# A six-layer macaron transformer on one core: routing logits taken token tile by token tile, one statistics chain for three token groups, and PE's down projection between gate and up

## The chip, the cores and the metric

The kernel runs on one core of a Trainium2 chip. The metric is the device time of the whole program in microseconds (us). Engines are named as the profile names them: PE is TensorE's matmul side and PEld its weight loads, DVE is VectorE, ACT is ScalarE, POOL is GpSimd, SP is SyncE, which issues DMAs.

## The reference, cut to what matters

2048 tokens of 128 features pass through six layers in fp32, each of them added to its own input after a layer norm without weights:

```python
x = x + 0.5 * L0_ffn(layernorm(x))    # F0a: 8 experts, hidden 512, top 2
x = x + L0_attn(layernorm(x))         # A0: 16 heads of 8, causal
x = x + 0.5 * L0_ffn(layernorm(x))    # F0b
x = x + 0.5 * L1_ffn(layernorm(x))    # F1a: 16 experts of 128, top 8, and one shared expert
x = x + L1_attn(layernorm(x))         # A1: one head of 128, full attention
x = x + 0.5 * L1_ffn(layernorm(x))    # F1b
```

```python
# F1: a gated MLP for each expert, weighted by the router
scores = sigmoid(x @ gate_w.T)
combine = the scores of the top 8 of scores + expert_bias, over their sum, * 2.826
y = sum over e of combine[e] * (silu(x @ w_gate[e]) * (x @ w_up[e])) @ w_down[e]
y = y + (silu(x @ shared_gate) * (x @ shared_up)) @ shared_down
# F0: softmax(x @ w_gate.T), top 2, sum of cw[e] * (gelu(x @ W1[e] + b1[e]) @ W2[e] + b2[e])
```

Every expert is computed for every token; those that a token did not choose have the weight 0.

## The kernel before, in words

The kernel is written straight onto the engines: each engine has its own program, and semaphores order them. Tokens go in four groups of 512 (`GROUPS`, `GW`), each of four tiles of 128 (`GT`). Products are made in three passes (`split3`, lines 457 to 461): both operands are split into a high and a low fp32r part, and high x high, high x low and low x high are summed in PSUM. So each fp32 tile that PE is to read first needs a high part (a copy on ACT) and a low part (a subtraction on DVE).

**A prelude** (lines 397 to 614) prepares a group for an expert layer, spread over the group before it by generators. DVE makes the layer norm's statistics (`bn_stats` and `bn_aggr` for four tiles), takes the inverse root in 12 small dependent instructions on the tile `nt` (lines 410 to 427), and normalises into `xn` (line 435). PE transposes `xn` (line 446), ACT and DVE split the result into `xT_hi` and `xT_lo` (lines 451, 455). Then come the routing logits: PE multiplies the gate, each column of it repeated up to 128 columns, with the 512 tokens (three matmuls of 512 columns), ACT copies the result to `lgT` (line 470), PE transposes it back in four pieces (line 475), and from there ACT and DVE make the expert weights `cwpad` (lines 545 to 579 in F1: one Exp on ACT with a table load before and after it, nine steps on DVE). PE transposes `cwpad` (line 535), DVE copies it to `cwT` (line 540), and SP stores it in DRAM and loads it back, spread over all partitions, as `cwb`. All of this uses PSUM bank 7, so each step waits for the one before.

**F0** (lines 713 to 789): per expert 12 matmuls for the four hidden chunks, Gelu and the high part on ACT, the low part `h_lo` on DVE (line 744), and, one expert later, 12 matmuls down.

**F1** (lines 859 to 946): 17 experts per group. Per expert e PE does gate (3 matmuls), up (3), and the down projection of expert e-4 (3); ACT does Silu (`sg`, line 905) and `hs_hi` of e-1 (line 888); POOL multiplies `sg` with the expert's weight (`sgw`, line 843); DVE multiplies `sgw` with up's PSUM bank (`hs`, line 946), and subtracts for `hs_lo` (line 919). Gate has two PSUM banks, up three: up of expert e waits until `hs` of e-3 is done. In PE's loop the order is

```python
split3(pe, ps[:, e % 2, :], M1[:, e, 0, 0, :], ...)            # gate
wait(pe, hs_done, k - 1 if e < 2 else k - 2)
split3(pe, ps[:, UP_BANKS[e % 3], :], M1[:, e, 0, 1, :], ...)   # up
f1_pe_down(pe, v, e - DOWN_LAG)                                 # down of e-4
go_on(prelude, PE_STEPS[g].get(e, 0))                           # a step of the next group's prelude
```

Where a prelude's steps stand among the experts is written by hand: `PE_STEPS`, `ACT_STEPS` and `DVE_STEPS` (lines 618 to 623) name the expert at which each engine takes its next steps; DVE has three places per expert: ahead of `hs_lo` of e-1, between it and `hs` of e, and behind `hs`. In the third and last place the next group's statistics are begun too (`NEXT_DVE`). F0 has such a table in `f0_dve` (line 770). In A0, whose order is a sorted list of steps, the first prelude of F0b is set in as the steps P0 to P4; in A1 the first prelude of F1b runs in the last two of its eight units, and units 1 to 5 are a loop (`eng.Fori`, line 1730).

## Time and profile before

| what | value |
|---|---|
| time, median of 3 runs | 1585.54 us (1584.01 to 1588.66) |
| the profiled execution's own time | 1583.94 us |
| its span, first to last instruction | 1581.8 us, 21577 instructions |
| busy, of the span | PE 90%, PEld 64%, DVE 72%, ACT 60%, POOL 26% |
| mean granted TensorE clock | 0.952 of 2.4 GHz |

How to read it: the busy time of PE is that of matmuls whose ends are modelled and which overlap, so PE counts as busy while a row of matmuls runs, at full or at half clock; what PE loses is seen in its waits, and in the granted clock. The layers follow each other: F0a to about 237 us, A0 to 807, F0b to 1009, F1a to 1203, A1 to 1388, F1b to the end.

### The profile page before, as it was taken

What the parts mean: (1) busy time and instruction counts of PE and PEld (TensorE: products, weight loads), DVE (VectorE), ACT (ScalarE), POOL (GpSimd) and SP (SyncE); (2) the same over time, 40 slices, a digit from 0 to 9 for tenths busy, and PEclk for the clock granted to TensorE, in tenths of its full rate; (3) what the DMA queues carried; (4) which work ended last, traced back from release to release, by engine and by line L of the source; (5) the groups of instructions that cost most, each with busy time, mean ns of one, the idle gap of its engine ahead of it and who ended that gap; (6) DMA issues with size and microseconds to landing.
All of it is one profiled execution on the core that took longest, in us unless ns stands there. A gap on an engine that the chain in (4) does not pass through costs nothing.

```text
span 1581.8 us, 21577 instructions
## 1 busy us (share of the span) xinstructions
...
## 2 busy tenths in 40 slices
...
DMA packets 23944, 67.99 MB, mean 43 GB/s; under 512 B 2592, under 2 KB 13088, under 8 KB 19552
## 3 DMA queue, kind: packets, MB, share of 16 engines
...
q8 instruction: 53, 0.87, 0.2%
...
## 4 chain that ended last, share of the span: by engine, by line
PE 64%; DVE 20%; ACT 7%; issue 6%; POOL 2%; DMA 0%; DVEq 0%; ACTq 0%; POOLq 0%
PE ps L459 11%; PE ps L460 10%; PE ps L461 10%; PE ps L1186 9%; PE ps L1204 8%; PE ps L1167 8%; DVE hs L946 4%; ACT hs_hi L888 3%; DVE hs_lo L919 2%; DVE h_lo L744 2%; DVE xn L435 1%; PE ps L1597 1%; ACT prob L1289 1%; DVE ps L1314 1%; DVE mx L1317 1%
## 5 line engine op out<-in xcount | busy, mean ns | idle before, releaser
L1289 ACT ACTIVATE prob<-ps 128x512 f32<-128x512 f32 (+3 forms) x640 | 300.0, 538 | 131.0 <-PE ps L1204 128.3
L1317 DVE TENSOR_REDUCE mx<-ps 128x1 f32<-128x384 f32 (+2 forms) x384 | 220.0, 602 | 64.1 <-PE ps L1186 64.0
L1186 PE MATMUL ps<-kT_m,qT_m 128*128 128x512 f32 (+3 forms) x640 | 220.0, 425 | 5.5 <-POOL qT_m L1388 1.9
L733 ACT ACTIVATE h<-ps,b1T 128x512 f32<-128x512 f32 x256 | 165.9, 683 | 73.4 <-PE ps L461 43.0
L1186 PEld LDWEIGHTS ps<-kT_m,qT_m 128*128 128x128 f32 x640 | 116.8, 198 | 126.8 <-DVE mx L1317 58.2
L744 DVE TENSOR_TENSOR h_lo<-h,h_hi 128x1024 fp32r<-128x1024 f32 x128 | 159.4, 1251 | 39.6 <-ACT h_hi L738 39.1
L919 DVE TENSOR_TENSOR hs_lo<-hs,hs_hi 128x512 fp32r<-128x512 f32 x136 | 123.9, 911 | 82.0 <-ACT hs_hi L888 81.0
L1314 DVE CUSTOM_DVE_ANT_0 ps<-ps,maskw 128x512 f32<-128x512 f32 (+3 forms) x256 | 155.9, 625 | 36.7 <-PE ps L1186 36.3
L843 POOL TENSOR_TENSOR sgw<-sg,cwb1a 128x512 f32<-128x512 f32 x64 | 85.2, 1332 | 305.4 <-ACT sg L905 287.5
L888 ACT ACTIVATE hs_hi<-hs 128x512 fp32r<-128x512 f32 x136 | 85.7, 630 | 120.1 <-DVE hs L946 120.0
L1167 PE MATMUL ps<-prob,vq 128*32 128x512 f32 (+3 forms) x1280 | 150.1, 541 | 1.4 <-POOL prob L1378 1.2
L738 ACT ACTIVATE h_hi<-h 128x1024 fp32r<-128x1024 f32 x128 | 135.8, 1061 | 4.1
L1204 PE MATMUL ps<-qT_b,xT_hi 128*128 128x512 f32 (+3 forms) x384 | 122.4, 391 | 3.9 <-ACT prob L1289 3.5
L905 ACT ACTIVATE sg<-ps 128x512 f32<-128x512 f32 x136 | 80.7, 593 | 69.3 <-PE ps L461 65.8
L459 PE MATMUL ps<-xT_hi,M 128*128 128x512 f32 x272 | 115.8, 426 | 6.5 <-DVE hs L946 5.5
L459 PE MATMUL ps<-h_hi,W 128*128 128x512 f32 x256 | 103.7, 405 | 12.4 <-DVE h_lo L744 12.3
L461 PE MATMUL ps<-xT_hi,M 128*128 128x512 f32 x272 | 111.5, 410 | 0.0
L460 PE MATMUL ps<-xT_lo,M 128*128 128x512 f32 x272 | 111.5, 410 | 0.0
L459 PE MATMUL ps<-xT_hi,W 128*128 128x512 f32 x256 | 108.0, 422 | 0.8 <-DVE x L1342 0.8
L843 POOL TENSOR_TENSOR sgw<-sg,cwb1b 128x512 f32<-128x512 f32 x64 | 84.7, 1327 | 84.5 <-ACT sg L905 74.8
L460 PE MATMUL ps<-xT_lo,W 128*128 128x512 f32 x256 | 102.8, 401 | 0.0
L461 PE MATMUL ps<-xT_hi,W 128*128 128x512 f32 x256 | 102.6, 401 | 0.0
...
## 6 DMA issues: line engine op xcount, KB each, us to landing
...
```

What stands on the lines that cost most here:

```text
L459: nc.tensor.matmul(o, w_hi, m_hi, start=start, stop=False)
L460: nc.tensor.matmul(o, w_hi, m_lo, start=False, stop=False)
L461: return nc.tensor.matmul(o, w_lo, m_hi, start=False, stop=stop)
L733: nc.scalar.activation(h[:, c, :], ps[:, c, :], ACT.Gelu, bias=b1T[:, e * CH + c:e * CH + c + 1]).then_inc(h_done, 1)
L744: nc.vector.tensor_tensor(h_lo[:, slot:slot + 2, :], h[:, 2 * pair:2 * pair + 2, :], h_hi[:, slot:slot + 2, :], ALU.subtract).then_inc(h_l ...
L843: nc.gpsimd.tensor_tensor(sgw[:, j % 2, :], sg[:, (j + 1) % 3, :], cwb1[q % 2][:, j % CW1, :], ALU.mult).then_inc(sgw_done, 1)
L1167: last = nc.tensor.matmul(ps[32 * hd:32 * hd + 32, 7, jd * P:], vq[:, kt, 9 * hd:9 * hd + 32], prob[:, (u % 2) * 4 + hd, jd * P:], start=k ...
L1186: nc.tensor.matmul(o, qT_m[:, g % 2, hd, t * P:(t + 1) * P], kT_m[:, k0:k1], start=True, stop=True).then_inc(mx_ps, 1)
L1204: nc.tensor.matmul(ps[:, 4 + i % 3, jd * P:], keys, queries[:, jd * P:], start=True, stop=True).then_inc(s0_ps, 1)
L1289: nc.scalar.activation(prob[:, (u % 2) * 4 + hd, jd * P:], ps[:, 4 + i % 3, jd * P:], ACT.Exp, scale=SCALE0).then_inc(exp0_done, 1)
L1314: nc.vector.tensor_tensor_reduce(out=ps[:, bank, 0:w], in0=ps[:, bank, 0:w], in1=maskw[:, GW - w:], scale=1.0, scalar=NEG, op0=ALU.add, op ...
L1317: nc.vector.tensor_reduce(out=mx0[:, g % 2, t, hd, c:c + 1], in_=ps[:, bank, 0:w], axis=AX.X, op=ALU.max).then_inc(mx_done, 1)
```

## The change

It does five things. The routing logits are made with the tokens as weights and the gate as the moving operand, so they arrive with tokens on partitions: per tile of 128 tokens three matmuls of 8 (F0) or 16 (F1) columns, 12 for a group, in place of three of 512; ACT's copy to `lgT` and PE's four transposes behind it are gone, and with them one step of each prelude on PE and on ACT. The statistics of groups 1 to 3 of an expert layer are made together while group 0 runs: 12 `bn_stats`, 12 `bn_aggr`, and one inverse-root chain on 12 columns in place of three on 4. In F1, PE does gate, then down of e-4, then up. In F1, ACT instead of DVE copies `cwT` for groups 1 to 3. In A1 units 1 to 5 are written out instead of looped. The tables of steps are new. "Inner" preludes are those of groups 1 to 3.

```diff
+        def batch_dve_stats(dve, n, layer, xsem, xcount):
+            wait(dve, xsem, xcount)
+            base = layer * LNB
+            m = (GROUPS - 1) * GT
+            for t in range(m):
+                nc.vector.bn_stats(bst[:, t, :], x[:, GT + t:GT + t + 1, :]).then_inc(lnb_step, 1)
...
+            for t in range(m):
+                nc.vector.bn_aggr(mv[:, t, :], bst[:, t, :]).then_inc(lnb_step, 1)
...
+            yield from inverse_root(dve, lnb_step, base + 2 * m, v, y, a, b, mv[:, :, 1])
...
         def pre_pe_logits(pe, n, g, kind, bank=7):
             pe.wait_ge(xT_done, n + 1)
-            split3(pe, ps[:, bank, :], gate_hi[kind][:], gate_lo[kind][:], xT_hi[:, ds(g * GW, GW)], xT_lo[:, ds(g * GW, GW)]).then_inc(lgT_ps, 1)
-        def pre_act_logits(act, r, bank=7, lg=lgT):
-            nc.scalar.activation(lg[:], ps[:, bank, :], ACT.Copy).then_inc(lgT_done, 1)
-        def pre_pe_route(pe, r, bank=7, lg=lgT):
-                last = nc.tensor.transpose(ps[:, bank, t * P:(t + 1) * P], lg[:, t * P:(t + 1) * P], identf[:])
+            for t in range(GT):
+                w = slice(g * GW + t * P, g * GW + (t + 1) * P)
+                last = split3(pe, ps[:, bank, t * e:(t + 1) * e], xT_hi[:, w], xT_lo[:, w], gate_hi[kind][:], gate_lo[kind][:])
             last.then_inc(lg_ps, 1)
...
+        def pre_act_cw(act, r, g):
+            act.wait_ge(cw_ps, r + 1)
+            nc.scalar.activation(cwT[:, g, :], ps[:, 7, :], ACT.Copy).then_inc(cwT_done, 1)
...
-        PE_STEPS = ({6: 1, 8: 1, 10: 1, 13: 1}, {0: 1, 3: 1, 6: 1, 10: 1}, {0: 1, 3: 1, 6: 1, 10: 1}, {6: 1, 8: 1, 10: 1, 13: 1})
-        ACT_STEPS = ({7: 1, 9: 1, 11: 1}, {1: 1, 4: 1, 7: 1}, {1: 1, 4: 1, 7: 1}, {7: 1, 9: 1, 11: 1})
-        EARLY_DVE = {0: (2, 2, 1), 1: (2, 2, 1), 2: (1, 1, 1), 3: (1, 1, 0), 7: (0, 0, 1), 11: (0, 2, 2), 12: (2, 2, 1), 14: (0, 0, 1)}
-        NEXT_DVE = {12: (1, 1, 1), 13: (1, 1, 1), 14: (1, 1, 1), 15: (1, 1, 1), 16: (1, 1, 1)}
-        LATE_DVE = {1: (0, 0, 1), 7: (0, 1, 2), 8: (1, 1, 1), 9: (1, 1, 1), 11: (0, 0, 1)}
-        DVE_STEPS = (EARLY_DVE, LATE_DVE, LATE_DVE, EARLY_DVE)
+        PE_STEPS = ({6: 1, 9: 1, 13: 1}, {0: 1, 3: 1, 11: 1}, {0: 1, 3: 1, 11: 1}, {5: 1})
+        ACT_STEPS = ({7: 1, 11: 1, 14: 1}, {1: 1, 5: 1, 12: 1}, {1: 1, 5: 1, 12: 1}, {6: 1})
+        DVE_STEPS = ({0: (2, 2, 2), 1: (2, 2, 2), 2: (2, 2, 2), 3: (1, 0, 0), 7: (0, 0, 1), 11: (1, 1, 2), 12: (1, 2, 2)},
+                     {1: (0, 0, 1), 6: (0, 1, 1), 7: (1, 1, 1), 8: (1, 1, 1), 9: (1, 0, 0)},
+                     {1: (0, 0, 1), 6: (0, 1, 1), 7: (1, 1, 1), 8: (1, 1, 1), 9: (1, 0, 0)},
+                     {0: (1, 1, 1), 1: (1, 1, 1), 2: (1, 1, 1), 3: (1, 1, 1), 4: (1, 1, 1), 7: (0, 0, 1), 9: (1, 1, 1), 10: (1, 1, 1), 11: (1, 1, 1), 12: (1, 1, 1), 13: (1, 1, 1)})
+        NEXT_DVE = {15: (0, 0, 1)}
...
+        F0_FIRST = ((3, 3, 3, 3), (3, 3, 1, 0), (0, 0, 0, 1), (0, 0, 0, 2), (0, 0, 0, 1), (2, 2, 1, 1), (0, 0, 0, 1), (0, 0, 0, 0))
+        F0_INNER = ((1, 0, 0, 0), (0, 0, 0, 0), (0, 0, 0, 1), (0, 0, 0, 2), (0, 0, 0, 1), (2, 2, 1, 1), (0, 0, 0, 1), (0, 0, 0, 0))
+        F0_LAST = ((2, 2, 2, 3), (3, 3, 0, 0), (0, 0, 0, 1), (0, 0, 0, 0), (0, 0, 1, 2), (2, 2, 1, 1), (0, 0, 0, 1), (0, 0, 0, 0))
...
-                steps = ((2, 2, 2, 3), (3, 3, 0, 0), (0, 0, 0, 1), (0, 0, 0, 0), (0, 0, 0, 2), (0, 0, 3, 4), (0, 0, 0, 1), (0, 0, 0, 0))[e]
+                steps = (F0_FIRST, F0_INNER, F0_INNER, F0_LAST)[g][e]
...
                 split3(pe, ps[:, e % 2, :], M1[:, e, 0, 0, :], M1[:, e, 1, 0, :], m_hi, m_lo).then_inc(g1_ps, 1)
-                wait(pe, hs_done, k - 1 if e < 2 else k - 2)
-                split3(pe, ps[:, UP_BANKS[e % 3], :], M1[:, e, 0, 1, :], M1[:, e, 1, 1, :], m_hi, m_lo).then_inc(u1_ps, 1)
                 if e >= DOWN_LAG:
                     f1_pe_down(pe, v, e - DOWN_LAG)
                 elif not first:
                     f1_pe_down(pe, v - 1, E1S - DOWN_LAG + e)
+                wait(pe, hs_done, k - 1 if e < 2 else k - 2)
+                split3(pe, ps[:, UP_BANKS[e % 3], :], M1[:, e, 0, 1, :], M1[:, e, 1, 1, :], m_hi, m_lo).then_inc(u1_ps, 1)
...
+                if e == 0:
+                    pe.wait_ge(cwT_done, r + 1)
...
         def a1_units(eng, unit, prelude):
-            with eng.Fori(1, UNITS - 2) as r:
+            for r in range(1, UNITS - 2):
                 unit(eng, r, False, False)
```

In A0 the step P3 is gone, and P2's logits are followed by the softmax at once; the last group's table in F1 holds, in F1a, the steps that begin A1.

The instructions' order shows the change at three places. First PE in F1a, one expert of group 1. `M1` holds the experts' weights; the wait for `silu_done` stands before gate, that for `hs_done` before up, that for `hs_lo_done` before down. Before:

```order
L459 MATMUL ps<-xT_hi,M1 128x512 [waits silu_done]
L460 MATMUL ps<-xT_lo,M1 128x512
L461 MATMUL ps<-xT_hi,M1 128x512
L459 MATMUL ps<-xT_hi,M1 128x512 [waits hs_done]
L460 MATMUL ps<-xT_lo,M1 128x512
L461 MATMUL ps<-xT_hi,M1 128x512
L459 MATMUL ps<-hs_hi,M1 128x512 [waits hs_lo_done]
L460 MATMUL ps<-hs_lo,M1 128x512
L461 MATMUL ps<-hs_hi,M1 128x512
```

And now:

```order
L483 MATMUL ps<-xT_hi,M1 128x512 [waits silu_done]
L484 MATMUL ps<-xT_lo,M1 128x512
L485 MATMUL ps<-xT_hi,M1 128x512
L483 MATMUL ps<-hs_hi,M1 128x512 [waits hs_lo_done]
L484 MATMUL ps<-hs_lo,M1 128x512
L485 MATMUL ps<-hs_hi,M1 128x512
L483 MATMUL ps<-xT_hi,M1 128x512 [waits hs_done]
L484 MATMUL ps<-xT_lo,M1 128x512
L485 MATMUL ps<-xT_hi,M1 128x512
```

Down has changed places with up; nothing else of an expert has.

Second, PE in the same group where it makes the logits of group 2 (`gate1` is the gate of F1), up to the next expert's gate. Before, all of the logits' matmuls:

```order
L459 MATMUL ps<-xT_hi,gate1_hi 128x512 [waits xT_done]
L460 MATMUL ps<-xT_lo,gate1_hi 128x512
L461 MATMUL ps<-xT_hi,gate1_lo 128x512
L459 MATMUL ps<-xT_hi,M1 128x512 [waits silu_done]
L460 MATMUL ps<-xT_lo,M1 128x512
L461 MATMUL ps<-xT_hi,M1 128x512
```

Now, the last three of the twelve, which have 16 columns each, up to the same gate:

```order
L483 MATMUL ps<-gate1_hi,xT_hi 128x16
L484 MATMUL ps<-gate1_lo,xT_hi 128x16
L485 MATMUL ps<-gate1_hi,xT_lo 128x16
L483 MATMUL ps<-xT_hi,M1 128x512 [waits silu_done]
L484 MATMUL ps<-xT_lo,M1 128x512
L485 MATMUL ps<-xT_hi,M1 128x512
```

The operands have changed sides, and the four transposes of `lgT` that stood three experts further on are gone.

Third, DVE at the start of F1a, from the last residual of F0b to the first `hs_lo`; `bst`, `mv` and `nt` are the statistics, and `hs` is the first expert's product. Before:

```order
L764 SCALAR_TENSOR_TENSOR x<-ps,x 128x512 [waits y0t_ps]
L402 BN_STATS bst<-x 128x6 [waits x_done]
L402 BN_STATS bst<-x 128x6 x3
L406 BN_AGGR mv<-bst 128x2 [waits ln_step]
L406 BN_AGGR mv<-bst 128x2 x3
L410 TENSOR_SCALAR nt<-mv 128x4 [waits ln_step]
L414 TENSOR_SCALAR nt<-nt 128x4 [waits ln_step]
L946 TENSOR_TENSOR hs<-sg,ps 128x512 [waits silu_done,u1_ps]
L417 TENSOR_SCALAR nt<-nt 128x4 [waits ln_step]
L421 TENSOR_TENSOR nt<-nt 128x4 [waits ln_step]
L424 SCALAR_TENSOR_TENSOR nt<-nt 128x4 [waits ln_step]
L919 TENSOR_TENSOR hs_lo<-hs,hs_hi 128x512 [waits hs_hi_done]
```

And now:

```order
L796 SCALAR_TENSOR_TENSOR x<-ps,x 128x512 [waits y0t_ps]
L438 BN_STATS bst<-x 128x6 [waits x_done]
L438 BN_STATS bst<-x 128x6 x11
L444 BN_AGGR mv<-bst 128x2 [waits ln_step,lnb_step]
L444 BN_AGGR mv<-bst 128x2 x3
L984 TENSOR_TENSOR hs<-sg,ps 128x512 [waits silu_done,u1_ps]
L444 BN_AGGR mv<-bst 128x2 x8
L399 TENSOR_SCALAR nt<-mv 128x12 [waits lnb_step]
L402 TENSOR_SCALAR nt<-nt 128x12 [waits lnb_step]
L957 TENSOR_TENSOR hs_lo<-hs,hs_hi 128x512 [waits hs_hi_done]
L405 TENSOR_SCALAR nt<-nt 128x12 [waits lnb_step]
L409 TENSOR_TENSOR nt<-nt 128x12 [waits lnb_step]
```

Ahead of the first `hs` stand 12 `bn_stats` and 4 `bn_aggr` where 4, 4 and two small steps stood, and 8 more `bn_aggr` stand behind it; the small steps have 12 columns.

## Rows read from the trace of the kernel before

**Rows 1.** The page's chain that ended last, by engine.

```profile
PE 64%; DVE 20%; ACT 7%; issue 6%; POOL 2%; DMA 0%; DVEq 0%; ACTq 0%; POOLq 0%
```

**Rows 2.** Windows F0b and F1a: stretch, length, busy per engine (instructions), PEclk, DMA share, GB/s.

```profile
807.00:1003.00 196.00, 190.00 (x829) 151.11 (x830) 150.43 (x304) 164.82 (x213) 35.62 (x34) 0.98 0.18 63
1009.00:1203.00 194.00, 164.12 (x682) 127.63 (x683) 151.33 (x328) 93.54 (x156) 86.79 (x66) 0.94 0.23 85
```

**Rows 3.** PE's waits from 1009 us to the end: total us, times, longest.

```profile
PE ps L535 <- DVE cwpad L579: 31.6, 6, 7.1
...
PE ps L446 <- DVE xn L435: 5.5, 4, 1.5
...
PE ps L459 <- ACT yT L893: 2.3, 1, 2.3
```

**Rows 4.** PE's timeline, F1a, group 1: start, length, line, tiles [idle before].

```profile
1091.66 0.66 PE L535 MATMUL ps<-identf,cwpad 128*128 128x128 f32 x4 [4.09 <-DVE cwpad L579]
1092.08 0.48 PE L459 MATMUL ps<-xT_hi,M 128*128 128x512 f32 x1
```

**Rows 5.** PE's timeline, F1b, group 0.

```profile
1429.76 1.11 PE L535 MATMUL ps<-identf,cwpad 128*128 128x128 f32 x4 [6.75 <-DVE cwpad L579]
```

**Rows 6.** Windows of PE alone behind two such waits: stretch, length, busy, PEclk.

```profile
1091.66:1096.66 5.00, 5.00 (x17) 0.66 0.01 2
1138.37:1144.37 6.00, 6.00 (x17) 0.53 0.01 3
```

**Rows 7.** Timeline, F1a, group 0: DVE and ACT, one turn of the experts' chain.

```profile
1026.37 0.68 DVE L946 TENSOR_TENSOR hs<-sgw,ps 128x512 f32<-128x512 f32 x1
...
1027.08 0.64 ACT L888 ACTIVATE hs_hi<-hs 128x512 fp32r<-128x512 f32 x1 [0.87 <-DVE hs L946]
...
1027.75 0.69 DVE L919 TENSOR_TENSOR hs_lo<-hs,hs_hi 128x512 fp32r<-128x512 f32 x1 [0.70 <-ACT hs_hi L888]
...
1028.36 0.68 DVE L946 TENSOR_TENSOR hs<-sgw,ps 128x512 f32<-128x512 f32 x1
```

**Rows 8.** Timeline, F1a, group 2: PE's down between up and the next gate, POOL's `sgw`.

```profile
1117.18 0.40 PE L460 MATMUL ps<-hs_lo,M 128*128 128x512 f32 x1
...
1117.21 1.31 POOL L843 TENSOR_TENSOR sgw<-sg,cwb1a 128x512 f32<-128x512 f32 x1 [0.80 <-ACT sg L905]
1117.41 0.40 PE L461 MATMUL ps<-hs_hi,M 128*128 128x512 f32 x1
```

**Rows 9.** ACT's timeline, F1a, group 1: the tables that the router's Exp loads.

```profile
1078.62 1.28 ACT L547 ACT_TABLE_LOAD   x1
...
1080.15 1.28 ACT L905 ACT_TABLE_LOAD   x1
```

**Rows 10.** PE's timeline, F1a, group 0: the logits wait.

```profile
1031.93 0.80 PE L459 MATMUL ps<-xT_hi,gate_hi 128*128 128x512 f32 x1 [2.51 <-DVE xT_lo L455]
```

**Rows 11.** PE's timeline, F0a and A0: matmuls with a narrow operand.

```profile
66.83 0.61 PE L979 MATMUL ps<-a0up,a0raw 64*128 64x12 f32 x4
67.30 0.36 PE L982 MATMUL ps<-a0up,a0raw 64*128 64x8 f32 x2
...
798.01 0.43 PE L1167 MATMUL ps<-prob,vq 128*32 128x128 f32 x8 [0.50 <-POOL prob L1378]
```

**Rows 12.** DVE's timeline, start of F1a: statistics of four tiles.

```profile
1010.50 0.87 DVE L402 BATCH_NORM_STATS2 bst<-x 128x6 f32<-128x128 f32 x4
1011.52 0.38 DVE L406 BATCH_NORM_AGGREGATE mv<-bst 128x2 f32<-128x6 f32 x4
```

**Rows 13.** PE's timeline, F0a, group 0.

```profile
44.61 0.80 PE L459 MATMUL ps<-h_hi,W 128*128 128x512 f32 x1 [5.14 <-DVE h_lo L744]
```

**Rows 14.** PE's timeline, A1, where one turn of the loop ends.

```profile
1265.01 0.28 PE L461 MATMUL ps<-a1w_hi,o_lo 128*128 128x128 f32 x1
1265.32 1.25 PE L1597 MATMUL ps<-identf,prob 128*128 128x128 f32 x8
```

More of the change, by code:

```diff
@@ L106, in program @@
         graw = sb("graw", [P, E0 + E1])
-        gate_hi = [sb(f"gate{i}_hi", [P, P], F32R) for i in range(2)]
-        gate_lo = [sb(f"gate{i}_lo", [P, P], F32R) for i in range(2)]
+        gate_hi = [sb(f"gate{i}_hi", [P, e], F32R) for i, e in enumerate((E0, E1))]
+        gate_lo = [sb(f"gate{i}_lo", [P, e], F32R) for i, e in enumerate((E0, E1))]
         r_ex = sb("r_ex", [P, GT, E1])
@@ L694, in f0_pe_back, with f0_pe @@
             last.then_inc(y0t_ps, 1)
-        def f0_pe(pe, g, u, n, first, split, prelude, weights=None):
+        def f0_pe(pe, g, u, n, r, first, split, prelude, weights=None):
             pe.wait_ge(xT_done, n + 1)
@@ L857, in f1_pe_back, with f1_pe @@
             last.then_inc(y1t_ps, 1)
-        def f1_pe(pe, g, v, n, first, split, prelude):
+        def f1_pe(pe, g, v, n, r, first, split, prelude):
             pe.wait_ge(xT_done, n + 1)
```

146 lines of the change are left out of this document (78 added, 68 removed).

## The prediction

> **What bounds the kernel now.** I read the chain of waits first: PE holds 64% of it, DVE 20%, ACT 7% [rows 1], so a change counts where it shortens PE's work or the waits in it. Next the windows by layer, which show two regimes [rows 2]. In F0b PE is busy 190.00 of 196 us at a granted clock of .98: nothing but fewer PE instructions can help there. In F1a it is busy 164.12 of 194 us at .94: there PE waits, and part of its busy time runs at half clock. PE's waits from F1a on say for what [rows 3]: 31.6 us in six waits for the router's weights `cwpad` (the longest 7.1), 5.5 us for `xn`, 2.3 us for `yT`. A `cwpad` wait stands in PE's own order in mid-group: four transposes of .42 us in all, behind an idle of 4.09 us [rows 4], or 6.75 us in group 0 of F1b [rows 5]. Two stretches right behind such waits show a clock of .66 over 5 us and .53 over 6 us with PE busy throughout [rows 6]: a wait is paid twice.
>
> F1's second limit is near. Per expert PE has nine matmuls at a cadence of .23 us [rows 8], 2.09 us with rounding of the cadence; the loop `hs` (DVE), `hs_hi` (ACT), `hs_lo` (DVE) turns in 1.99 us [rows 7]. When DVE or ACT falls behind, it regains only .10 us per expert. In group 0 of F1 and of F0a, DVE is late already: PE waits 5.14 us there for `h_lo` [rows 13].
>
> **The gains, term by term.**
> - a) The four `cwpad` waits of groups 1 and 2 of both F1 layers: 31.6 - 7.1 - 6.75 = 17.7 us (two group-0 waits taken off). With logits that need no copy and no transposes back, ACT's Exp stands at expert 5 instead of 7 (4.2 us), DVE's last step is in its first place of expert 9 and not its third (nearly one turn of 1.99), and PE asks at expert 11 instead of 10 (2.1). Each margin exceeds none of the longest waits alone, but together some 8 us stand against 17.7 / 4 = 4.4 us. I take all 17.7.
> - b) The half clock behind these four: (1 - .66) x 5 = 1.7 and (1 - .53) x 6 = 2.8 us [rows 6], mean 2.25, four times 9.0.
> - c) The group-0 waits of 7.1 and 6.75 remain, since the order there gives the chain no such margin: its two table loads of 1.28 us [rows 9] still stand in it. With a copy and a transpose step fewer and the steps of the shared statistics out of its way I take 1.5 off each: 3.0.
> - d) PE's wait of 2.51 us for `xT_lo` ahead of the logits [rows 10], one expert later in the layer's new table (9 for 8), falls to about 1; the same in F1b: 3.0, and with it two spells of half clock at the smaller price of b, 3.4. Together 6.4.
> - e) The `xn` waits, 5.5 us, fall away: the inverse root of groups 1 to 3 is long done when their normalisation stands.
> - f) The wait for `yT`, 2.3 us [rows 3], came with DVE full of the next layer's statistics at the group's end; these now stand one per place. With one spell of 1.7: 4.0.
> - g) A1's loop: at its turn PE takes .31 us where its step is .11 [rows 14], five turns: 1.0.
>
> Sum of gains: 17.7 + 9.0 + 3.0 + 6.4 + 5.5 + 4.0 + 1.0 = 46.6 us.
>
> **The costs.**
> - h) Statistics moved forward. Ahead of an expert layer's first products DVE gets 8 more `bn_stats` and 8 more `bn_aggr`; four take .87 and .38 us [rows 12], so 1.74 + .76 = 2.5 us per layer. F0a, where DVE is late [rows 13], pays all of it; the other three layers between 0 (hidden ahead of the first `hs_lo`) and 2.5, taken as 1.25. 2.5 + 3 x 1.25 = 6.3; bounds 2.5 and 10.0. The inverse root itself has as many small instructions, of 12 columns for 4, and there is one for three: no price.
> - i) Logits on PE. Off: three wide matmuls and four transposes, .69 + .42 [rows 4, 8] = 1.11 us. New: twelve matmuls with 128-column weights and 8 or 16 moving columns. The nearest row is one with 12 moving columns: four start in 67.30 - 66.83 = .47 us, .118 each [rows 11], so 12 cost 1.41, +.30 per prelude. The lower end is the matmul with 32-column weights, .43 / 8 = .054 [rows 11], so .65, -.46. I take .118, whose weights are new each time as here. It counts where PE has nothing to spare: six inner preludes of F0 and, now that a is gone, two of F1: 8 x .30 = 2.4; bounds -3.7 and 2.4.
> - j) A wait behind the one removed. `up` of expert e asks for `hs` of e-3. While PE waited for `cwpad`, DVE and ACT caught up; now they don't. Per group ACT has extra work of 2 x 1.28 for tables and two copies (`xT_hi`, and now `cwT`) of .64 like `hs_hi` [rows 7, 9]: 3.84 us; 17 experts regain 17 x .10 = 1.7. What is left, 2.14, PE waits at `up`: four groups, 8.6. Bounds: 0, if the three banks of `up` take it up, and 17.7, if all of a returns.
>
> Sum of costs: 17.3.
>
> **Down ahead of up by itself** I cost at nothing. It makes `up` end where down did, .70 us later, 1117.41 + .40 = 1117.81, while POOL's `sgw`, which `hs` also needs, ends at 1117.21 + 1.31 = 1118.52 [rows 8]. `sgw` covers it with .71 us to spare; and PE asks for `hs` .70 us later, which is slack for j. Without that cover see the third rival. ACT's new wait for PE's transposes ahead of `cwT` (expert 12, transposes at 11) would hold up `sg` and `hs_hi` behind it; PE runs ahead of ACT, so I cost the wait at nothing. SP's store and load of `cwb` move with `cwT`: from expert 11 to the group's end 6 x 2.09 = 12.5 us are left, 2.1 fewer; were that too little, POOL's first `sgw` would be late. The logits' copy that ACT loses in 16 preludes is beside PE's work.
>
> **The sum.** -46.6 + 17.3 = -29.3 us. The profiled execution took 1583.94 us (span 1581.8, and 2.1 around it), so it would take 1554.6; the median of the runs is 1.6 above it: **1556.2 us**, the forecast. By the bounds of h to j with the gains kept, about 1546 to 1566.
>
> A rule on the small matmuls: the row with 12 moving columns gives .118 us for each [rows 11]. The Trainium skill (TensorE: Matmul & The Clock Gate, Back-to-back issue gap) puts a matmul of 1 to 64 columns at about 60 cycles or 25 ns apart. By that, as an estimate, the twelve would cost .30 us and the sum would be some 9 us lower, against +2.4 by the row; that a row here shows the .118 behind new weights speaks against using it.
>
> **The rivals.**
> - The stalls come back. The wait of j returns half of a and b, (17.7 + 9.0) / 2 = 13.4 us: **1569.6**. For it: the two limits differ by .10 us an expert [rows 7, 8]. Against it: PE asks later, and up has three banks.
> - PE is the bound in F1 as well. The slack holds (no j, -8.6), and the earlier order clears the group-0 waits too (7.1 + 6.75 - 3.0 = 10.9, and two spells of 2.25): 1556.2 - 8.6 - 10.9 - 4.5 = **1532**. For it: F0b shows PE packed at .98 [rows 2]. Against it: both table loads stay in that chain.
> - Slower: `up` behind down sets the end of `hs`. From the gate's end, `sgw` ends 2.09 us later in [rows 8] (1117.81 - 6 x .23 = 1116.43), `up` now 1.38 later. At half clock six matmuls take 2.8 us and pass 2.09. If PE then no longer leads, each turn of the loop waits for it and stays at half clock's side: .70 us for each of 4 x 17 x 2 = 136 experts, 95 us: **1651**. It decides once `up`'s end passes `sgw`'s. Against it: .71 us of margin at full clock.
> - The small matmuls are cheap, .054 us as in the 32-column row [rows 11]: 8 x .76 = 6.1 less, **1550**. The skill's figure above would point this way.
> - It does not do what it says: the chain to `cwpad` hangs on ACT's Exp behind `sg` and the tables, not on the logits, and a and b stay: 1556.2 + 26.7 = **1583**, no change. Against it: Exp itself stands two experts earlier.
>
> **How the numbers follow.** Forecast .50, stalls back .22, PE the bound .14, cheap matmuls .06, slower .04, no change .04. The range reaches from 1532 (PE the bound) to 1576, the first rival with h and some of j at their upper ends; outside lie the two last cases and the tails. The likeliest case's own range is 1546 to 1566. About .3% (4.8 us) is what a measurement can tell from no change; faster by more than that is the sum of the first four cases, .92; the same .04; slower .04.
>
> **What would show it.** Right: two `cwpad` waits of about 5 us instead of six with 31.6; no `xn` wait; PEclk of F1a up from .94 to about .97, and F1a's span from 194 to some 176 us; PE's waits at `up` for `hs` of about 2 us per group; the wait for `h_lo` in F0a up from 5.1 to about 7.6; narrow matmuls .118 apart; `hs` released by `sgw`, not by `up`. Wrong: long waits of `up` for `hs` (the first rival), `hs` released by `up` (the third), `cwpad` waits still six (the last), or F0b longer than 196 us by more than 1.

## The result and the profile after

The changed kernel takes 1538.89 us (median of 4 runs, 1535.45 to 1544.43); the kernel before, beside it on the same chip, 1585.84 (4 runs). The ratio is 0.9706, 95% interval 0.9673 to 0.9738. The forecast was 1556.2 with a range of 1532 to 1576, so the time lies in the range, but 17 us below the forecast: 47 us were gained where 29 were expected. The profiled execution took 1535.45 us, its span is 1533.3, which is 48.5 us less than before.

The chain that ended last, by engine, of the kernel after, against [rows 1]:

```profile
PE 68%; DVE 17%; ACT 7%; issue 6%; POOL 2%; DMA 0%; DVEq 0%; ACTq 0%; POOLq 0%; SPq 0%
```

Windows of the kernel after, with the columns of [rows 2]: as long a stretch of F0b, the whole of F1a from F0b's last residual addition on DVE's line `x` to its own last, and the stretch from the addition of F1a's group 0 to that of group 1. An addition stands some 20 us behind the next group's first gate, so this last stretch holds about half of group 1 and half of group 2.

```profile
804.00:1000.00 196.00, 191.87 (x856) 153.44 (x855) 147.55 (x281) 162.81 (x209) 34.53 (x33) 0.98 0.18 64
1004.95:1177.05 172.10, 159.49 (x696) 124.94 (x695) 136.49 (x318) 91.55 (x156) 87.67 (x66) 0.98 0.26 94
1071.51:1110.68 39.17, 38.61 (x178) 31.03 (x177) 29.16 (x61) 23.28 (x40) 21.80 (x17) 1.00 0.31 109
```

And the windows of the kernel before, for the same F1a and the same stretch between two additions:

```profile
1009.77:1206.11 196.34, 166.46 (x694) 129.27 (x692) 153.85 (x344) 94.62 (x158) 86.02 (x66) 0.94 0.23 83
1080.30:1127.00 46.70, 40.71 (x174) 31.60 (x173) 38.22 (x82) 24.03 (x41) 21.39 (x16) 0.96 0.25 91
```

The stretch of F0b hardly moved: PE was packed and still is. The stretch between two additions in F1a went from 46.70 to 39.17 us; PE is idle in .56 of it, and its clock is 1.00 throughout. There PE is the bound. All of F1a went from 196.3 to 172.1, 24 us less, where the forecast looked for 18 less (from 194 to some 176).

PE's waits in the kernel after, from 1004 us to the end, as [rows 3] before (total us, times, longest):

```profile
PE ps L552 <- DVE cwpad L600: 9.2, 2, 5.3
PE ps L483 <- DVE xT_lo L479: 9.0, 6, 4.8
...
PE ps L483 <- ACT sg L943: 3.1, 8, 0.6
...
PE ps L483 <- DVE hs L984: 2.3, 4, 0.8
PE ps L483 <- ACT yT L931: 2.0, 2, 1.1
...
PE ps L470 <- DVE xn L459: 1.3, 1, 1.3
```

Six waits for `cwpad` have become two, 31.6 us have become 9.2; `xn` went from 5.5 to 1.3. The four waits of the middle groups (1 and 2) are gone because their chain is earlier. In group 1 of F1a, before, these are PE's first gate, ACT's Exp and DVE's last step (PE's transposes behind them are in [rows 4]):

```profile
1060.44 0.40 PE L459 MATMUL ps<-xT_hi,M 128*128 128x512 f32 x1
...
1079.91 0.22 ACT L547 ACTIVATE r_ex<-ps 128x64 f32<-128x64 f32 x1
...
1090.86 0.75 DVE L579 SCALAR_TENSOR_TENSOR cwpad<-r_ex,r_s 128x64 f32<-128x64 f32 x1
```

And after, with PE's transposes:

```profile
1051.09 0.39 PE L483 MATMUL ps<-xT_hi,M 128*128 128x512 f32 x1
...
1064.66 0.23 ACT L568 ACTIVATE r_ex<-ps 128x64 f32<-128x64 f32 x1
...
1076.71 0.56 DVE L600 SCALAR_TENSOR_TENSOR cwpad<-r_ex,r_s 128x64 f32<-128x64 f32 x1
...
1078.50 0.60 PE L552 MATMUL ps<-identf,cwpad 128*128 128x128 f32 x4
```

Counted from the group's first gate, Exp starts at 13.6 us instead of 19.5, and `cwpad` is done at 26.2 instead of 31.2. PE asks for it at 27.4 us; before, it asked at 27.1 (the start of the transposes less their idle of 4.09) and got it 4.1 us later. Its request stands one expert later in the table, yet comes no later in time: PE's waits and wide matmuls ahead of it are fewer.

The two `cwpad` waits that are left are those of group 0. PE's timeline of the kernel after shows both, and the half clock behind the first:

```profile
1043.01 1.11 PE L552 MATMUL ps<-identf,cwpad 128*128 128x128 f32 x4 [3.88 <-DVE cwpad L600]
1043.78 0.78 PE L483 MATMUL ps<-xT_hi,M 128*128 128x512 f32 x1
...
1397.98 1.11 PE L552 MATMUL ps<-identf,cwpad 128*128 128x128 f32 x4 [5.27 <-DVE cwpad L600]
```

Where did the 48.5 us come from? By layer, 45.5 lie in the two F1 layers; F0a and F0b are 2.6 shorter each (F0a within what its opening varies by, see below), A1 is 1.8 longer. PE's busy time on the page fell from 1430.7 to 1414.8 us, so 15.9 are busy time and the other 32.6 are idle time. The number of PE's instructions rose from 7100 to 7180, so the busy time is mostly clock: of the three-pass products' matmuls of 512 columns, 160 take over .55 us instead of .4 before and 89 after; each occupies about .2 us more, some 14 us. This split is that of one execution of each kernel: the profiles of e1 and e3 below, with the same middle groups, have 1420.4 and 1421.0 us of busy time.

### The profile page after: what moved, and what is told of

Same layout as the page of the kernel before. It is cut to its first block, busy times and chain, and to the rows that moved or that the text cites. A ratio compares the mean times of both kernels' runs of the same rounds, so it can differ in the third digit from the quotient of the medians.

```text
span 1533.3 us, 21371 instructions
## 1 busy us (share of the span) xinstructions
PE 1414.8 (92%) x7180; PEld 1010.3 (66%) x7180; DVE 1103.4 (72%) x2583; ACT 944.4 (62%) x1635; POOL 418.6 (27%) x536
## 4 chain that ended last, share of the span: by engine, by line
PE 68%; DVE 17%; ACT 7%; issue 6%; POOL 2%; DMA 0%; DVEq 0%; ACTq 0%; POOLq 0%; SPq 0%
PE ps L483 12%; PE ps L485 12%; PE ps L484 12%; PE ps L1223 9%; PE ps L1241 9%; PE ps L1204 9%; DVE hs L984 3%; ACT hs_hi L926 3%; DVE hs_lo L957 2%; PE ps L1631 1%; ACT prob L1324 1%; DVE ps L1347 1%; DVE h_lo L776 1%; DVE xn L459 1%; DVE mx L1350 1%
## 5 line engine op out<-in xcount | busy, mean ns | idle before, releaser
L957 DVE TENSOR_TENSOR hs_lo<-hs,hs_hi 128x512 fp32r<-128x512 f32 x136 | 113.3, 833 | 75.3 <-ACT hs_hi L926 74.4
L483 PE MATMUL ps<-xT_hi,M 128*128 128x512 f32 x272 | 111.8, 411 | 5.5 <-ACT sg L943 3.1
L485 PE MATMUL ps<-xT_hi,M 128*128 128x512 f32 x272 | 108.2, 398 | 0.0
L484 PE MATMUL ps<-xT_lo,M 128*128 128x512 f32 x272 | 107.9, 397 | 0.0
L485 PE MATMUL ps<-xT_hi,W 128*128 128x512 f32 x256 | 102.5, 400 | 0.0
L484 PE MATMUL ps<-h_lo,W 128*128 128x512 f32 x256 | 100.1, 391 | 0.0
```

Source lines behind the costliest of these rows:

```text
L483: nc.tensor.matmul(o, w_hi, m_hi, start=start, stop=False)
L484: nc.tensor.matmul(o, w_hi, m_lo, start=False, stop=False)
L485: return nc.tensor.matmul(o, w_lo, m_hi, start=False, stop=stop)
```

## The experiments

In the middle groups of the two F1 layers PE is the bound after the change and was not before. One table, from the profile of each kernel, therefore serves all of them, in us: the length of F1a from the last residual of F0b to its own last one, and of F1b from A1's last residual to its own; then, for both layers together, the length of the groups 0 and of the four middle groups, each from PE's first gate of the group to its first gate of the next.

| kernel | F1a | F1b | sum | groups 0 | middle groups | median of the runs |
|---|---|---|---|---|---|---|
| before | 196.3 | 188.0 | 384.3 | 102.4 | 188.7 | 1585.8 |
| after | 172.1 | 166.7 | 338.8 | 92.6 | 156.2 | 1538.9 |
| e1, up first | 171.6 | 167.3 | 338.9 | 94.1 | 156.3 | 1539.3 |
| e2, late route | 186.1 | 179.1 | 365.2 | 92.7 | 182.4 | 1566.2 |
| e3, F0 statistics apart | 172.0 | 167.0 | 339.0 | 92.8 | 156.2 | 1540.4 |
| e4, logits alone | 198.5 | 190.2 | 388.7 | 105.8 | 189.8 | 1590.1 |
| e5, order alone | 197.4 | 188.8 | 386.1 | 102.4 | 189.3 | 1584.1 |
| e6, four copies | 175.1 | 169.9 | 345.0 | 92.7 | 162.4 | 1548.2 |
| e7, ten copies | 182.0 | 176.7 | 358.7 | 93.8 | 173.7 | 1559.7 |
| e8, transposes at 15 | 169.9 | 165.7 | 335.6 | 86.9 | 158.8 | 1536.5 |
| e9, F1 statistics apart | 175.6 | 170.4 | 345.9 | 92.4 | 163.6 | 1546.9 |
| e10, place alone | 187.7 | 180.3 | 368.0 | 102.5 | 172.6 | 1567.1 |
| e11, group 0 spread | 168.4 | 162.8 | 331.2 | 83.7 | 157.5 | 1534.4 |

The medians outside F1 carry a few us that are no part of an edit: the first group of F0a took from 110.7 to 115.0 us in the profiles of the changed kernel and its variants. The lengths in F1 are the finer measure, those of the middle groups above all.

**e1, up first.** The changed kernel with the old order of PE in F1.

```diff
+                wait(pe, hs_done, k - 1 if e < 2 else k - 2)
+                split3(pe, ps[:, UP_BANKS[e % 3], :], M1[:, e, 0, 1, :], ...)
                 if e >= DOWN_LAG:
                     f1_pe_down(pe, v, e - DOWN_LAG)
...
-                wait(pe, hs_done, k - 1 if e < 2 else k - 2)
-                split3(pe, ps[:, UP_BANKS[e % 3], :], M1[:, e, 0, 1, :], ...)
```

> The changed kernel with PE's old order in F1 (gate, up, down of e-4); all else as changed. Theory A (slack): in the middle groups of F1 the changed kernel has hs of e done about 1.75 us before up of e+3 is issued; up first takes .70 of that, so nothing waits there, and only the first and last groups may lose: 0 to +4 us on 1538.9, 1539 to 1543. Theory B (the order is what keeps the forecast's term j away): PE waits for hs again, about 2 us in each of the four middle groups: 1547 or more. Third rival of the prediction in reverse (up behind down costs something): faster than 1537.

1539.25 us; F1 338.8 to 338.9. PE's waits for `hs` rise from 2.3 to 5.3 us in this kernel,

```profile
PE ps L483 <- DVE hs L984: 5.3, 6, 1.5
```

and the middle groups take 156.3 us for 156.2. The 1.5 more in the groups 0 are about what the half clock behind F1b's `cwpad` wait of 5.27 us differs by, 11 slow matmuls for 4. Theory A holds: the order earns nothing here.

**e5, order alone.** The kernel before with the new order, the same edit the other way.

> The kernel before with PE's new order alone in F1 (gate, down of e-4, up). Theory A (neither down nor up is waited for where PE leads): 0, within 3 us of 1583 to 1585. Theory B (the later up saves waits for hs, 5.5 us in five places): -3 to -6 us. Third rival of the prediction (hs then waits for up at half clock): slower, by 5 us or more.

1584.07 us; ratio to before 1.0005, 0.9987 to 1.0022. Nothing again, neither way, and the third rival of the prediction, 95 us, is gone: `up` behind down does not set the end of `hs`. The headline of the change is the part without effect.

**e2, late route.** The changed kernel with the routing of the middle groups of F1 at the old places.

```diff
-        PE_STEPS = ({6: 1, 9: 1, 13: 1}, {0: 1, 3: 1, 11: 1}, {0: 1, 3: 1, 11: 1}, {5: 1})
-        ACT_STEPS = ({7: 1, 11: 1, 14: 1}, {1: 1, 5: 1, 12: 1}, {1: 1, 5: 1, 12: 1}, {6: 1})
+        PE_STEPS = ({6: 1, 9: 1, 13: 1}, {0: 1, 3: 1, 10: 1}, {0: 1, 3: 1, 10: 1}, {5: 1})
+        ACT_STEPS = ({7: 1, 11: 1, 14: 1}, {1: 1, 7: 1, 11: 1}, {1: 1, 7: 1, 11: 1}, {6: 1})
...
-                     {1: (0, 0, 1), 6: (0, 1, 1), 7: (1, 1, 1), 8: (1, 1, 1), 9: (1, 0, 0)},
+                     {1: (0, 0, 1), 7: (0, 1, 2), 8: (1, 1, 1), 9: (1, 1, 1)},
```

> The changed kernel with the routing steps of the middle groups of F1 at the old places: ACT's Exp at expert 7 for 5, DVE's chain one expert later and ending in expert 9's third place, PE's transposes of cwpad at expert 10 for 11, ACT's copy at 11 for 12. Theory A (terms a and b of the forecast come from these places): the four waits for cwpad return with the half clock behind them, +20 to +27 us: 1559 to 1566. Theory B (shared statistics and new logits made the chain short wherever it stands): at most +5 us, below 1544.

1566.24 us, 27.3 more, and 26.4 in F1, of which 26.2 in the middle groups; the waits are back:

```profile
PE ps L552 <- DVE cwpad L600: 27.8, 6, 6.1
```

Terms a and b, 26.7 us, are these places, those of the chain's steps and of PE's request together, with the half clock that follows (150 slow matmuls for 89).

**e10, place alone.** The kernel before, PE's transposes of `cwpad`, and DVE's copy behind them, two experts later in the middle groups, and nothing else.

```diff
-        PE_STEPS = ({6: 1, 8: 1, 10: 1, 13: 1}, {0: 1, 3: 1, 6: 1, 10: 1}, {0: 1, 3: 1, 6: 1, 10: 1}, {6: 1, 8: 1, 10: 1, 13: 1})
+        PE_STEPS = ({6: 1, 8: 1, 10: 1, 13: 1}, {0: 1, 3: 1, 6: 1, 12: 1}, {0: 1, 3: 1, 6: 1, 12: 1}, {6: 1, 8: 1, 10: 1, 13: 1})
...
-        LATE_DVE = {1: (0, 0, 1), 7: (0, 1, 2), 8: (1, 1, 1), 9: (1, 1, 1), 11: (0, 0, 1)}
+        LATE_DVE = {1: (0, 0, 1), 7: (0, 1, 2), 8: (1, 1, 1), 9: (1, 1, 1), 13: (0, 0, 1)}
```

> The kernel before with one thing moved: in the middle groups of F1, PE's transposes of cwpad at expert 12 for 10, and DVE's copy of cwT at 13 for 11. The chain that makes cwpad, the wide logits and the separate statistics stay. Theory A (terms a and b are a matter of where PE asks): PE asks 4.2 us later where it waited 4.4 on average, so -17 to -27 us: 1558 to 1568. Theory B (the chain of ACT and DVE is behind anyhow, and as in the run with cwpad at 15 the wait only moves to the gate's wait for sg): -4 to -12 us, 1573 to 1581.

1567.05 us, 17.1 less, the near edge of theory A: two lines of the table bring over a third of the whole gain, with the old logits, and 16.1 of it in the middle groups. Their four waits for `cwpad` are gone; but a part of the stall only moved. The waits of this kernel from 1005 us on:

```profile
PE ps L535 <- DVE cwpad L579: 13.5, 2, 7.1
...
PE ps L459 <- DVE hs L946: 10.2, 9, 2.1
PE ps L459 <- ACT sg L905: 5.1, 3, 2.2
PE ps L446 <- DVE xn L435: 4.3, 4, 1.5
```

`hs` had 5.5 before, and `sg` under 1. PE now leads up to the point where DVE and ACT are late. The middle groups take 172.6 us together, against 156.2 after the full change; that difference came only with the change's other parts.

**e4, logits alone.** The kernel before with the new logits, every other step of F1 where it was; the two steps that fall away are empty (in A0 the logits stand two blocks later and the routing follows them at once, as in the change).

```diff
-            split3(pe, ps[:, bank, :], gate_hi[kind][:], gate_lo[kind][:], xT_hi[:, ds(g * GW, GW)], xT_lo[:, ds(g * GW, GW)]).then_inc(lgT_ps, 1)
+            for t in range(GT):
+                last = split3(pe, ps[:, bank, t * e:(t + 1) * e], xT_hi[:, w], xT_lo[:, w], gate_hi[kind][:], gate_lo[kind][:])
+            last.then_inc(lg_ps, 1)
...
-            pre_pe_route(pe, r)
             yield
```

> The kernel before with the new logits alone: twelve narrow matmuls, no copy to lgT, no transposes back; every other step at its old place (the two removed steps are empty). Theory A (in F1 the places of Exp and of the cwpad transposes decide): the four middle waits for cwpad stay, only the starts gain, 2 to 12 us: 1574 to 1584. Theory B (the logits themselves shorten the chain): 20 us or more, 1566 or less.

1590.13 us, ratio 1.0036 (1.0023 to 1.0049): slower, which neither theory expected. The `cwpad` waits stay, as A said (30.2 us of 31.6 in the row below): with ACT's and DVE's steps at their old experts the chain is not earlier for having two steps fewer. In group 1 of F1a Exp starts 20.1 us behind the group's first gate, where it was 19.5.

```profile
PE ps L528 <- DVE cwpad L572: 30.2, 6, 6.9
```

What grew is the half clock: 184 slow matmuls for 160, which at .2 each is 5 us, the size of the loss. Ten of the 24 stand behind the six `cwpad` waits. PE's timeline of this kernel behind the group-0 wait of F1a shows one such spell:

```profile
1054.30 1.12 PE L528 MATMUL ps<-identf,cwpad 128*128 128x128 f32 x4 [6.89 <-DVE cwpad L572]
1055.07 0.78 PE L459 MATMUL ps<-xT_hi,M 128*128 128x512 f32 x1
...
1058.63 0.63 PE L461 MATMUL ps<-hs_hi,M 128*128 128x512 f32 x1
1059.05 0.59 PE L459 MATMUL ps<-xT_hi,M 128*128 128x512 f32 x1
1059.48 0.40 PE L460 MATMUL ps<-xT_lo,M 128*128 128x512 f32 x1
```

Full speed returns 5.2 us after the wait's end; in the kernel before, behind a wait of 7.13 at the same place, the matmul at 1055.31 is the first at full speed, 3.0 us after the end at 1052.27. Of the six spells five are longer and one is shorter (61 slow matmuls for 51). But the spell behind one and the same wait differs between kernels as well: behind 5.27 us in group 0 of F1b stand 4 slow matmuls in the changed kernel and 11 in e1. That the narrow logits lengthen the spells is therefore not shown; why this kernel is slower is open.

**e3, F0 statistics apart.** The changed kernel with one statistics chain per group in F0, at the old places.

```diff
-                    preludes = [inner_dve(dve, n + g + 1, ..., r // GROUPS, *loaded) for g in range(GROUPS - 1)]
+                    preludes = [inner_dve(dve, n + g + 1, ..., r // GROUPS - 2, *loaded) if k else prelude_dve(...) for g in range(GROUPS - 1)]
...
-                steps = (F0_FIRST, F0_INNER, F0_INNER, F0_LAST)[g][e]
+                steps = F0_LAST[e] if g == 3 else ((2, 2, 2, 3), (3, 3, 0, 0), (0, 0, 0, 1), (0, 0, 0, 2), (0, 0, 0, 1), (2, 2, 1, 1), ...)[e]
```

> The changed kernel with one statistics chain for each group in F0, as before; the shared chain stays in F1. Forecast (term h: 2.5 us in F0a and 1.25 in F0b): 3.75 us come back, 1535. Theory A (what DVE does at the start of group 0 is beside PE's own weight-bound start): 0 to +2 us, 1539 to 1541, and F0a's first group as long as in the changed kernel.

1540.42 us, 1.5 more. No 3.75 us came back. In F0b's first group the shared chain does cost something: it takes 68.28 us in the changed kernel (804.30 to 872.58) and 67.30 here:

```profile
807.70:875.00 67.30, 66.59 (x290) 53.86 (x291) 49.15 (x111) 56.17 (x73) 0.00 (x0) 0.95 0.29 107
```

The other kernels with the shared chain take 68.28 to 68.32 there. In F0a the difference is below what its opening varies by.

**e9, F1 statistics apart.** The changed kernel with a chain per group in F1, at the places of before.

```diff
-                    preludes = [inner_dve(dve, n + g + 1, ...) for g in range(GROUPS - 1)]
+                    preludes = [apart_dve(dve, n + g + 1, ...) if k else inner_dve(dve, n + g + 1, ...) for g in range(GROUPS - 1)]
...
-        NEXT_DVE = {15: (0, 0, 1)}
+        NEXT_DVE = {12: (1, 1, 1), 13: (1, 1, 1), 14: (1, 1, 1), 15: (1, 1, 1), 16: (1, 1, 1)}
```

> The changed kernel with one statistics chain for each group in F1, at the places of before (experts 0 to 3 of group 0, experts 12 to 16 of the others); the shared chain stays in F0. Forecast (terms e and h: the xn waits of 5.5 us come back, 2 x 1.25 go): +3 us, 1542. Theory A (the shared chain frees DVE in the middle groups, and what DVE does ahead of group 0 is hidden there): +3 to +7 us, with xn waits of 4 to 5 us. Theory B (it makes no difference as long as the routing stands where it does): within 1 us.

1546.94 us, 8.0 more (7.1 in F1). The `xn` waits are back, 7.5 us in five from 1004 us on. The stretch between the additions of groups 0 and 1 of F1a grows from 39.17 to 41.27 us, and the one before it from 66.56 to 67.94:

```profile
1009.14:1077.08 67.94, 60.12 (x260) 46.94 (x258) 52.48 (x118) 35.42 (x58) 31.20 (x25) 0.95 0.23 88
1077.08:1118.35 41.27, 38.61 (x178) 31.06 (x177) 33.29 (x81) 23.58 (x40) 21.79 (x17) 1.00 0.27 104
```

PE's busy time in the second stretch is 38.61, the same to the hundredth; the 2.1 us are idle. The first stretch reaches some 20 us into group 1, and it is there that it grows: by PE's gates the middle groups take 7.4 us more, 1.7 to 2.1 each, and the groups 0 take 92.4 for 92.6. That is theory A: the shared chain is a gain in the middle groups of F1, and in group 0, where the forecast had a cost, it is neither gain nor cost.

**e6, four copies.** The changed kernel with unneeded work: four extra copies of .63 us on ACT ahead of `hs_hi` in each middle group of F1.

```diff
+            extra = (4, 8, 10, 14)
+            if v % GROUPS in (1, 2) and e in extra:
...
+                nc.scalar.activation(spare[:], hs[:, e % 2, :], ACT.Copy).then_inc(copied, 1)
             nc.scalar.activation(hs_hi[:, e % SLOTS, :], hs[:, e % 2, :], ACT.Copy).then_inc(hs_hi_done, 1)
```

> The changed kernel with four extra ACT copies of .63 us, of hs into an unused tile, each ahead of hs_hi (experts 4, 8, 10 and 14), in each of the four middle groups of F1: 2.5 us more in the hs, hs_hi, hs_lo chain of a group. Theory A (slack): PE needs some 38.6 us for a middle group, with the prelude's own matmuls in it, and the chain 17 x 1.99 = 33.8, so 4.8 us are spare where the forecast's term j counted 1.7: 0 to +2 us on 1538.9. Theory B (term j: the spare time is used up by tables and copies): each copy is paid by a wait of up for hs, 4 x 2.5 = +10 us, 1549.

1548.17 us, 9.3 more, of which 6.2 in F1 (3.0 and 3.2). Theory A's number fell: 4.8 us spare was too much. Nor is every copy paid: 16 copies are 10.1 us, and the middle groups take 6.2 more. The stretch between the additions of groups 0 and 1 of F1a takes 40.73 us for 39.17:

```profile
1075.40:1116.13 40.73, 38.86 (x178) 30.93 (x177) 28.66 (x60) 25.33 (x44) 21.66 (x17) 1.00 0.30 105
```

so 1.56 of 2.5 us come out and about 1.0 is taken up. PE's timeline shows where, ahead of the first gate of group 2:

```profile
1093.31 0.40 PE L487 MATMUL ps<-xT_hi,M 128*128 128x512 f32 x1
...
1095.54 0.47 PE L485 MATMUL ps<-xT_hi,M 128*128 128x512 f32 x1 [1.83 <-ACT sg L950]
```

PE waits not at `up` for `hs`, but at the gate for `sg`. The same wait in the kernel after is .56 us:

```profile
1089.13 0.40 PE L485 MATMUL ps<-xT_hi,M 128*128 128x512 f32 x1
1090.09 0.47 PE L483 MATMUL ps<-xT_hi,M 128*128 128x512 f32 x1 [0.56 <-ACT sg L943]
```

**e7, ten copies.** The same with ten: `extra = (1, 2, 3, 4, 6, 8, 9, 10, 13, 14)`.

> As the run with four extra copies, with ten of them in each middle group: 6.3 us. Theory A (4.8 us spare of which tables and the two copies use some 1 to 2 behind DVE's own gaps): the spare time is passed, PE waits at up for hs: 3 us or more per group beyond the first 3 to 4, +6 to +14 us in all. Theory B (every copy is paid): +25 us. If even this costs nothing, the chain of hs is not near to setting PE's pace and term j had no ground at all.

1559.73 us, 20.8 more, between the two theories; 19.9 in F1, of which 17.5 in the middle groups. 40 copies of .63 are 25.2 us. With four copies 10.1 - 6.2 = 3.9 us are absorbed, 1.0 in each middle group; with ten 25.2 - 17.5 = 7.7, 1.5 to 2.4 in each. So a margin is there, but it is not one number: the changed kernel stands one to two us per middle group away from being bound by ACT's and DVE's chain, and of more work than that most is paid.

**e8, transposes at 15.** The changed kernel with PE's `cwpad` transposes of group 0 at expert 15 and ACT's copy at 16.

```diff
-        PE_STEPS = ({6: 1, 9: 1, 13: 1}, ...
-        ACT_STEPS = ({7: 1, 11: 1, 14: 1}, ...
+        PE_STEPS = ({6: 1, 9: 1, 15: 1}, ...
+        ACT_STEPS = ({7: 1, 11: 1, 16: 1}, ...
```

> The changed kernel with PE's transposes of cwpad in group 0 of both F1 layers at expert 15 for 13, and ACT's copy at 16 for 14. Theory A (the two waits left, 3.9 and 5.3 us, are a matter of the place): they fall away with the half clock behind one of them, -8 to -11 us: 1528 to 1531. Theory B (SP's store and load of cwb then come too late for group 1): POOL's first sgw of group 1 is late, PE waits for hs there, -5 us to +3 us.

1536.47 us, 2.4 less, F1 3.2 less. The time lies in theory B's range, but not by B's mechanism: PE's waits for `hs` are 2.3 us as in the changed kernel. The waits for `cwpad` are gone as A said, but a new wait stands at the next group's first gate, in F1a

```profile
1055.75 0.47 PE L483 MATMUL ps<-xT_hi,M 128*128 128x512 f32 x1 [2.14 <-ACT sg L943]
```

and one of 2.20 in F1b: 9.2 us of waits became 4.3. The groups 0 take 5.7 us less and the middle groups 2.6 more. At the end of group 0 ACT and DVE are late themselves.

**e11, group 0 spread.** The same, with all of group 0's steps apart and its logits an expert earlier.

```diff
-        PE_STEPS = ({6: 1, 9: 1, 13: 1}, ...
-        ACT_STEPS = ({7: 1, 11: 1, 14: 1}, ...
-        DVE_STEPS = ({..., 3: (1, 0, 0), 7: (0, 0, 1), 11: (1, 1, 2), 12: (1, 2, 2)},
+        PE_STEPS = ({5: 1, 8: 1, 15: 1}, ...
+        ACT_STEPS = ({6: 1, 10: 1, 16: 1}, ...
+        DVE_STEPS = ({..., 3: (1, 0, 0), 6: (0, 0, 1), 11: (0, 1, 2), 12: (1, 1, 1), 13: (1, 1, 1)},
```

> The changed kernel with the prelude steps of group 0 of both F1 layers spread out as in the middle groups: PE's steps at experts 5, 8, 15 for 6, 9, 13, ACT's at 6, 10, 16 for 7, 11, 14, DVE's routing at experts 11 to 13 with one or two steps a place for up to two. Theory A (group 0 loses by the bunching of steps in expert 11 and 12, and by the place of the cwpad transposes): no wait for cwpad, and the wait for sg that took its place in the run with cwpad at 15 under 1 us: 1528 to 1534. Theory B (the chain of hs in group 0 is late by the shared statistics and the tables, wherever the steps stand): as that run, a wait for sg of 2 us in each layer, 1535 to 1539.

1534.37 us (5 runs), ratio to before 0.9689 (0.967 to 0.9708). That is at the edge of theory A's range. F1 is 7.6 us shorter than in the changed kernel, 3.7 and 3.9, with 8.9 less in the groups 0; the medians differ by 4.5, with intervals of the ratio that overlap. A wait of 1.67 for `cwpad`, which A did not have, is left in each layer, with no half clock behind it, and the stretch up to the addition of F1a's group 0 runs at a clock of 1.00 in 62.83 us for 66.56:

```profile
1005.43:1068.26 62.83, 57.77 (x259) 44.21 (x258) 48.27 (x114) 34.69 (x58) 32.73 (x25) 1.00 0.26 96
```

It is the fastest version of this study by its F1 layers.

## Why the prediction was right in its direction and 17 us off

**The gains were sized well in F1.** Forecast 46.6 us, of which 31.5 were waits of PE and 14.1 spells of half clock, with 1.0 for A1's loop. Measured 48.5 in the span, of which 32.6 idle time and 15.9 busy time, with the costs already taken off; in the middle groups 32.5, where a, b and e make 32.2. Single terms:
- a and b, the four `cwpad` waits with the half clock behind them: 26.7 forecast, 27.3 by e2. e10 adds that the place of PE's request alone is worth 17.1. The size was right, its reason less so: the margin of 8 us adds an earlier start and an earlier end of one chain, and a later request of PE. In group 1 of F1a `cwpad` is done 5.0 us earlier, and PE asks no later than before, so the margin is 1.2 us.
- c, group 0: the waits fell by 7.1 + 6.75 - 9.2 = 4.7 us, for 3.0.
- d, the logits: 2.5 fell to .81 in F1a and .86 in F1b, 3.3 us for 3.0; of the two spells behind them that were to go, the one in F1a is still there (seven slow matmuls from 1029.09).
- e, `xn`: 5.5 fell to 1.3; e9 puts the shared chain as a whole at 7.4 us in the middle groups of F1.
- f, `yT`: mis-sized. 2.3 us became 2.0 in two smaller waits; only the spell is gone.
- g, A1's loop: wrong. The step of .31 us that I put down to the loop [rows 14] is .40 with the units written out, from the last matmul of a unit to the next unit's transposes:

```profile
1236.85 0.27 PE L485 MATMUL ps<-a1w_hi,o_lo 128*128 128x128 f32 x1
1237.25 1.16 PE L1631 MATMUL ps<-identf,prob 128*128 128x128 f32 x8
```

A unit takes 17.00 us for 17.05: some .3 in five turns, not 1.0. And A1 as a whole did not gain: 181.5 us before, 183.4 after. What it lost stands in the two units in which F1b's first prelude runs. The windows of these two, of the kernel after, of the kernel before and of e4:

```profile
1305.63:1348.42 42.79, 38.28 (x249) 34.52 (x247) 32.89 (x98) 18.54 (x29) 0.00 (x0) 0.92 0.02 5
1334.09:1373.42 39.33, 34.82 (x241) 31.31 (x240) 32.46 (x99) 19.22 (x30) 0.00 (x0) 0.99 0.03 5
1340.59:1380.47 39.88, 35.30 (x248) 31.71 (x246) 32.46 (x99) 18.49 (x29) 0.00 (x0) 1.00 0.02 5
```

PE's time without work is 4.5 to 4.6 us in each; what is longer is its busy time, at a granted clock of .92 for .99. All nine kernels with the full change or most of it have 41.2 to 42.8 us at .92 to .96 there, the four built on the kernel before have 39.3 to 39.9 at .99 to 1.00. The narrow logits by themselves (e4) do not bring it. So the change costs A1 1.8 to 3.5 us of half clock that the forecast did not have, and which of its parts brings it is open. (In the two profiles A1 as a whole differs by less, as its last unit took 13.96 us before and 11.72 after; both values occur with the change and without it.)

**The step that failed is the costs:** 17.3 us were forecast and about 3 are found: 1.0 for h, some .8 for i, 1.2 for j. That is 14 of the 17 us by which the forecast missed.
- j, the largest (8.6), was wrong in place and size. No `up` of a middle group waits for `hs`; what is left is a wait of .56 us for `sg` at the first gate behind each middle group, 2.2 us for four where it was 1.0. I set DVE's and ACT's extra work of 3.84 us a group against 17 x .10 = 1.7, as if PE had only the experts to do. PE's group takes 38.6 us with the prelude's own matmuls in it, the chain 17 x 1.99 = 33.8: 4.8 us. 4.8 - 3.84 leaves 1.0, so nothing is to be paid, and the runs with extra copies found 1.0 per group absorbed with four and 1.5 to 2.4 with ten. The danger that the first rival names is near; the change stops one to two us per group short of it.
- h (6.3) is nothing in F1. Twelve statistics do stand ahead of the first `hs`, as the DVE timeline of the kernel after shows,

```profile
1005.68 2.42 DVE L438 BATCH_NORM_STATS2 bst<-x 128x6 f32<-128x128 f32 x12
1008.25 0.38 DVE L444 BATCH_NORM_AGGREGATE mv<-bst 128x2 f32<-128x6 f32 x4
1008.54 0.65 DVE L984 TENSOR_TENSOR hs<-sg,ps 128x512 f32<-128x512 f32 x1
1009.11 0.64 DVE L444 BATCH_NORM_AGGREGATE mv<-bst 128x2 f32<-128x6 f32 x8
```

and yet none of it is seen in PE's time: the groups 0 take 92.6 us with the shared chain and 92.4 without it (e9). That PE's first `down` is four experts away fits this, but was not tried. In F0b it costs 1.0. In F0a, where 2.5 were forecast, nothing is shown: the waits for `h_lo` went from 6.6 to 7.7 us, the longest from 5.14 to 3.61 where 7.6 was looked for, and with the shared chain the profiles range from 6.0 to 8.3, without it from 6.0 to 7.5.
- i (2.4) was a little high in price and charged in too many places. The narrow matmuls start .11 us apart in PE's timeline of the kernel after:

```profile
51.84 0.25 PE L483 MATMUL ps<-gate_hi,xT_hi 128*128 128x8 f32 x1
51.95 0.25 PE L484 MATMUL ps<-gate_lo,xT_hi 128*128 128x8 f32 x1
52.06 0.25 PE L485 MATMUL ps<-gate_hi,xT_lo 128*128 128x8 f32 x1
```

That is close to the .118 of [rows 11]. With the new logits alone (e4) the four packed stretches between additions in F0, which end at groups 1 and 2, are .16 to .25 us longer each (47.13 to 47.37 at F0a's group 1), against .30, .8 in all. The Trainium skill (TensorE: Matmul & The Clock Gate, Back-to-back issue gap) puts 1 to 64 columns at about 25 ns. With new weights of 128 columns for each, as here, .11 us is what was measured, and the measurement decides.

**Down ahead of up,** costed at nothing, is worth nothing (e1, e5). The rival "PE is the bound" (1532, chance .14) is what happened in the middle groups and not in group 0, and the time, 1538.9, is nearer to it than to the forecast; e11 takes a large part of the rest and ends at 1534.

One sum of the prediction does not come out. With all the bounds of h, i and j, from 2.5 - 3.7 + 0 to 10.0 + 2.4 + 17.7, the time would be 1537.7 to 1569, not 1546 to 1566; the measured time lies at the lower end of that, and outside the likeliest case's own range as it was given.
